# Attention kernel: a new order for VectorE in a batch's first two steps, and ScalarE issuing half of one tile's transfers

## What was changed

In a batch's first unit, steps 0 and 1, VectorE adds the bias to the scores before `low_q` and `low_k` of the next tile, not behind them. In step 0 `early_norms` of the third tile moves from before them to behind them, and the low parts of two x tiles (first batch only) move from behind the bias and q's and k's work to between the two. In a batch's last unit SyncE issues 8 of the last tile's 16 transfers, and ScalarE the other 8, in step 8, right behind `high_att` and ahead of its `high_probs`.

```diff
-            def turn_probs(U, i, first):
+            def turn_probs(U, i, first, last):
...
                     for k in range(BLOCKS):
-                        to, what = block_of(i, a, (a + k) % BLOCKS)
-                        sp.dma_start(to, what).then_inc(probs_back[t % 2], 16)
+                        if not (last and i == TILES - 1 and k >= BLOCKS // 2):
+                            to, what = block_of(i, a, (a + k) % BLOCKS)
+                            sp.dma_start(to, what).then_inc(probs_back[t % 2], 16)
...
+            def send_last_probs(U):
+                t = tile(U, TILES - 1)
+                act.wait_ge(probs_turned, t * G)
+                act.wait_ge(weighed, homes_free(U, TILES - 1))
+                for a in range(BLOCKS):
+                    for k in range(BLOCKS // 2, BLOCKS):
+                        to, what = block_of(TILES - 1, a, (a + k) % BLOCKS)
+                        act.dma_start(to, what).then_inc(probs_back[t % 2], 16)
...
                     if not (first and i <= LAG):
                         high_att(U, i)
+                    if i == TILES:
+                        send_last_probs(U)
...
                     lows = lows[HIGH_SLOTS:]
-                    if first and i == 0:
-                        early_norms(tile(U, 2))
                     if first and i == 1 and U == 0:
                         for t in range(HT + 2, TILES):
                             low_x(0, t)
+                    if first and i < LAG:
+                        between = chunks
                     for k in range(ahead, between):
                         bias(U, i, k)
+                    if first and i == 0 and U == 0:
+                        for t in range(HT, HT + 2):
+                            low_x(0, t)
...
                     for k in range(between, chunks):
                         bias(U, i, k)
-                    if first and i == 0 and U == 0:
-                        for t in range(HT, HT + 2):
-                            low_x(0, t)
+                    if first and i == 0:
+                        early_norms(tile(U, 2))
```

More of the change, by code:

```diff
@@ L335, in attention @@
                         rec_away(U, i)
-                        turn_probs(U, i, first)
+                        turn_probs(U, i, first, last)
                         if last and i == TILES - 1:
```

## The computation

```python
# x: (2, 1024, 512), 32 query heads, 8 kv heads, head size 128, all float32
x = L0_attn_x
xn = _layernorm(x, axis=-1)
# attention of xn
q, k = _rmsnorm(q, q_norm_w), _rmsnorm(k, k_norm_w)
scores = jnp.einsum('bkgqd,bksd->bkgqs', qg, k) / math.sqrt(HD)
bias = jnp.where(rel > 0, NEG_INF, slopes[:, :, None, None] * rel)   # causal, ALiBi
attn = jax.nn.softmax(scores + bias[None], axis=-1)
out = jnp.einsum('bkgqs,bksd->bkgqd', attn, v)
s = out.reshape(b, s, H * HD) @ Wo.T
# gated feed-forward of xn, inner size 1376
g = _silu((_silu(xn @ w_gate.T) * (xn @ w_up.T)) @ w_down.T)
return x + s * g
```

## The kernel as it stood

| what | value |
|---|---|
| median time, 3 runs | 2310.16 us |
| the profiled execution, its time / its span | 2305.63 us / 2303.8 us |
| PE busy | 2193.3 us (95%) |
| DVE busy | 1806.7 us (78%) |
| ACT busy | 1330.2 us (58%) |
| POOL busy | 792.2 us (34%) |
| chain that ended last | PE 85%, DVE 5%, issue 4%, SPq 2%, POOL 2%, ACT 2%, DMA 1% |
| transfers | 278.93 MB, mean 121 GB/s |

### Its profile

How to read it: one execution, slowest core, us unless ns; L and a number is a source line. 1 busy time by engine, 2 the same in 40 slices (tenths; PEclk the granted TensorE clock), 3 DMA queues, 4 the chain that set the end, 5 groups by cost and what they waited for, 6 DMA issues and landing times.

```text
span 2303.8 us, 37079 instructions
## 1 busy us (share of the span) xinstructions
PE 2193.3 (95%) x10928; PEld 1845.2 (80%) x10928; DVE 1806.7 (78%) x3917; ACT 1330.2 (58%) x3700; POOL 792.2 (34%) x2053
## 2 busy tenths in 40 slices
PE   5999999999999999799989999999999999998998
PEld 5888888888888888588877888878888878876887
DVE  5889899999989989723369898989898989896132
ACT  3666666666666666433356666666666666654333
POOL 1424242424242424144514242424242424221443
PEclk8999999999999999999999999999999999999999
DMA  2454556454545454623325555555545555445223
GB/s 97 128 122 122 128 123 126 126 127 125 124 123 128 124 127 123 164 83 133 119 77 127 126 125 127 123 124 126 128 122 127 124 128 122 101 122 137 96 96 110
DMA packets 432682, 278.93 MB, mean 121 GB/s; under 512 B 55520, under 2 KB 416096, under 8 KB 428512
## 3 DMA queue, kind: packets, MB, share of 16 engines
q1 hardware_dynamic: 432480, 276.56, 48.0%
HBM read 119.12 MB, written 6.29 MB: 54 GB/s over the span
## 4 chain that ended last, share of the span: by engine, by line
PE 85%; DVE 5%; issue 4%; SPq 2%; POOL 2%; ACT 2%; DMA 1%; DVEq 0%; ACTq 0%; POOLq 0%
PE out_ps L425 17%; PE out_ps L437 14%; PE score_ps L411 10%; PE even_ps L388 7%; PE qkv_ps L388 6%; PE third_ps L411 5%; PE score_ps L499 5%; PE qkv_ps L499 5%; PE even_ps L389 3%; PE qkv_ps L389 3%; PE even_ps L515 3%; SPq L306 2%; DVE probs L831 1%; PE third_ps L515 1%; PE out_ps L515 1%
## 5 line engine op out<-in xcount | busy, mean ns | idle before, releaser
L845 DVE TENSOR_TENSOR pT_lo<-pT_lo,pT_hi 128x512 fp32r<-128x512 f32 x576 | 380.1, 704 | 95.1 <-ACT pT_hi L595 95.0
L587 ACT ACTIVATE probs<-probs,low_min 128x896 f32<-128x896 f32 (+7 forms) x512 | 394.9, 780 | 97.4 <-DVE low_min L820 95.6
L595 ACT ACTIVATE pT_hi<-pT_lo 128x512 fp32r<-128x512 f32 x576 | 330.7, 622 | 173.5 <-PE out_ps L425 119.9
L831 DVE STREAM_TRANSPOSE probs<-probs 128x896 f32<-128x896 f32 (+7 forms) x512 | 373.9, 753 | 0.7
L1045 POOL TENSOR_SCALAR rs_x<-sq_sum 128x5 f32<-128x5 f32 x122 | 33.6, 275 | 901.2 <-ACT natural L563 898.6
L425 PE MATMUL out_ps<-pT_hi,kv_hi 128*128 128x512 f32 x576 | 236.6, 411 | 50.0 <-issue 45.8
L600 ACT ACTIVATE attT_hi<-att 128x512 fp32r<-128x512 f32 x128 | 81.0, 632 | 328.6 <-DVE att L852 328.6
L425 PE MATMUL out_ps<-pT_hi,kv_lo 128*128 128x512 f32 x576 | 225.9, 392 | 0.0
L425 PE MATMUL out_ps<-pT_lo,kv_hi 128*128 128x512 f32 x576 | 225.5, 392 | 0.0
L437 PE MATMUL out_ps<-o_hi,attT_hi 128*128 128x512 f32 x512 | 213.1, 416 | 9.3 <-DVE attT_lo L859 9.3
L820 DVE CUSTOM_DVE_ANT_0 probs<-score_ps,rel_sb,slope 128x384 f32<-128x384 f32 (+5 forms) x352 | 203.7, 589 | 1.9 <-PE score_ps L411 1.1
(11 more groups left out here) (203 smaller groups left out, 6052.1 us busy)
## 6 DMA issues: line engine op xcount, KB each, us to landing
qkv_raw<-w_ffn_dram SPq DMA_DIRECT2D x44, 768.0 KB, 4.3
att<-rec_out_at SPq DMA_DIRECT2D x128, 256.0 KB, 5.1
pT_lo<-probs SPq DMA_DIRECT2D x256, 128.0 KB, 3.6
pT_lo<-probs SPq DMA_DIRECT2D x256, 112.0 KB, 3.6
pT_lo<-probs SPq DMA_DIRECT2D x256, 96.0 KB, 3.1
qkv_raw<-w_qkv_dram SPq DMA_DIRECT2D x15, 1536.0 KB, 6.5
pT_lo<-probs SPq DMA_DIRECT2D x256, 80.0 KB, 2.6
o_raw<-w_o_dram SPq DMA_DIRECT2D x16, 1024.0 KB, 5.5
```

What stands on the lines that cost most here:

```text
L587: act.activation(row, row, ACT.Exp, scale=-1.0, bias=low_min[:, i % 2, h, HEAD_CHUNKS[i] - 1:HEAD_CHUNKS[i]], accum_out=row_sum[:, i % 2, ...
L595: act.activation(pT_hi[:, (U * TURNS + n) % HIGH_SLOTS, :], home(i, j).bitcast(F32), ACT.Copy).then_inc(probs_high, 1)
L831: dve.transpose(row, row).then_inc(probs_turned, 1)
L845: dve.tensor_tensor(out=home(i, j), in0=home(i, j).bitcast(F32), in1=pT_hi[:, (U * TURNS + n) % HIGH_SLOTS, :].bitcast(F32), op=ALU.subtra ...
```

## Timing with the edit

The edit cost 0.55% of the run time.

| | before | after |
|---|---|---|
| median time, 6 runs each | 2308.05 us | 2320.45 us (2317.33 to 2322.75) |
| ratio to before | | 1.0055, 95% interval 1.0045 to 1.0065 |
| span of the profiled execution | 2303.8 us | 2320.9 us |

A forecast was written before the change was run, and what follows sets the result against it. The prediction took TensorE to bound the kernel as a whole. It summed 2310.2 - 1.7 (second batch's start) + 3.6 (both ends of attention) = 2312.1 us and predicted 2312 us, range 2305 to 2318 us.

The forecast's parts named there:

- The chain: End of attention, both batches: ScalarE's issues delay high parts, low parts, VectorE's addition to y and TensorE's weighing, 1.8 us per batch.
- the term for issuing: End of attention: eight transfers take ScalarE the same 5.23 us as SyncE, so y is added at 965.1, not 963.26.
- the sum of 3.6 us for both batches: End of attention, twice: TensorE's next weighing waits for the addition to y, 1.8 us lost per batch.
- The start of the second batch: With bias first, exponentials start at about 1184.7, 1.7 us earlier, and through SyncE's gapless queue this should reach the end.
- The start of the first batch: Steps 0 and 1: x tiles between bias and q's work, low_q and low_k ahead of transposes; nothing gained, nothing lost.
- The rival: Both ends: ScalarE issues in a small part of SyncE's time, no loss there, about 2306.8 us; no chance of its own.

## Afterwards

### Why the prediction was wrong

The main cause: in each batch's last kv group ScalarE issues 8 transfers ahead of the high parts of the next tile to be weighed (tile 6), and while it does, the high parts, VectorE's low parts, VectorE's addition to y and TensorE's weighing all stand still. As SyncE issued its own half at the same time, this took ScalarE 8.45 us and not the 5.2 us forecast, and behind the longer wait TensorE ran part of the weighing at its lower clock. That cost 14.2 us in the profiled execution (6.7 us in the first batch and 7.5 us in the second). The prediction had 3.6 us for it, and 1.9 us in all. With this part of the change alone the kernel took 2324.79 us against 2308.46 us; with the same 8 transfers issued behind four of those high parts it took 2310.71 us. The whole change took 2320.45 us against 2308.05 us.

- **The chain was right.** The prediction said that ScalarE's issuing would hold back the high parts, the low parts and the addition to y, that the weighing of tile 6 waits for that addition, and that the earlier arrival of the last tile's probabilities brings nothing. The trace shows the first links, with TensorE idle for 5.77 us and released by the addition to y. The last one holds too, though the probabilities came 2.1 us sooner and not "some 5 us" (SyncE's last issue ended 9.48 us after the scaling of tile 5's attention, before 11.55 us): from the first feed-forward weight to the second batch's first projection it is 197.8 us before and after. It is 197.7 us also in the kernel where SyncE issued its eight only after ScalarE's had landed, with that last issue ending 15.94 us after the scaling.
- **The step that failed first is the term for issuing.** Eight transfers issued by ScalarE were priced at the 5.23 us that they take SyncE, which made the addition to y 1.8 us late. That held only for ScalarE issuing alone: 5.47 us for the eight, and the addition 1.8 us late, in a kernel where SyncE held its own eight back. In the changed kernel both engines issued at once: ScalarE needed 8.45 us for eight, SyncE 2.97 and 4.87 us for its two fours, and the addition was 4.8 us late. In the second batch it was 5.7 us late; there it had had less to wait for TensorE before (2.29 us, not 3.13 us), so that even issuing alone made it 2.7 us late. Over 9.2 us (957.65 to 966.89) the pair issued 16 transfers and one other, where SyncE alone had needed 11.3 us (955.92 to 967.23) for the same: splitting took 2 us off, not half. The Trainium skill, DMA: Bandwidth & Descriptors, section "Issuing engines are not separate DMA queues", says that transfers issued from several engines run on the same DMA engines and interleave, and that issuing from several at once saves only the sequencer's time for issuing; here it saved 2 of 11.3 us of issuing. In the stretches compared here the transfers did not move faster either: the DMA engines carried 191 GB/s while both issued (960 to 964 us) and 199 GB/s with SyncE alone (958 to 962 us in the kernel before). What inside the chip the two queues wait for, the runs don't show. ScalarE's first two issues were not slowed (0.71 and 0.63 us, with SyncE beside them); the six behind them took longer (0.70 to 1.46 us).
- **A term was missing: TensorE's clock.** After the gap of 5.77 us the weighing ran partly at the lower level (granted clock 0.71 in 970 to 978 us, against 1.00 before) and took 1.9 us more; 1.9 us in the second batch, where the clock was 0.61 (2112 to 2120 us). Where ScalarE issued alone, in 5.47 us, and the gap was 3.06 us, the clock was 0.79 there and the loss 3.3 us at the end of the first batch's attention, of which 1.8 us had been forecast, and 4.5 us at the second's. That kernel was 9.2 us slower than before in all. So even if the issuing had taken about the time it was priced at, the sum of 3.6 us for both batches would have been too low.
- **The start of the second batch was about right.** A gain of 1.7 us was forecast from exponentials that follow the table load at once; the exponentials came 1.7 us and SyncE's queue 1.9 us earlier relative to the batch, and the transfer of the reciprocals too. The profiled execution gave 1.3 us of it back to the lower clock about 1227 us, where six matmuls took 2.90 us instead of 1.63 us. The kernel with the transfers alone, with the old start, shows a lower clock there as well (0.72 in 1230 to 1236 us), so it isn't tied to the new order; the profiled execution before had been spared it (1.00 in 1218 to 1224 us). So how much of the gain reaches the end can't be told from these two traces.
- **The start of the first batch** was taken as nothing. There, q's and k's low parts behind the bias made TensorE wait 1.45 us for the next projection in step 1, a wait that the kernel before did not have. Both starts alone took 2308.15 us against 2308.46 us, ratio 1.0000 (0.9989 to 1.0011): no loss of 12 us comes from there. What each start brings to the whole time stays open, as it lies within that interval of 2.5 us to either side.
- **The rival was the wrong way round.** The strongest case named was that ScalarE issues more cheaply than SyncE. (It also counted the start's gain of 1.7 us in each batch, where the forecast itself had given the first batch none.) That it might be dearer while SyncE issues too was not weighed, and the range ended at 2318 us.

### What to carry to other kernels

Issuing a transfer occupies the in-order queue of the engine that does it, here 0.65 to 0.69 us each with one queue issuing, and 1.1 to 1.4 us on average on ScalarE with SyncE issuing too; on an engine with compute work, write the issues ahead of a stretch where that engine is idle anyway, and look at what stands behind them down to the busiest engine. ScalarE idled for 6 us behind its next four instructions, and writing the issues there took 14 of the 16 us away. Price issues on a second queue by whether the first one is issuing at the same moment, and when a change lengthens TensorE's idle time, look whether the matmuls behind it run slower: here a gap of 0.83 us was followed by a granted clock of 1.00, one of 3.06 us by 0.79 and one of 5.77 us by 0.71.

### What was not expected of the hardware

- Two queues issuing strided transfers of 32 partitions at once made each other slower: 8 issues from ScalarE took 8.45, 8.47 and 8.72 us with SyncE issuing beside them, 5.47 us without. Single ones took between 0.63 and 1.46 us in the kernel after, and 0.62 to 0.73 us alone (ns min/median/max, for the kernel after and for the one where SyncE waits):

```profile
L610 ACTq DMA_DIRECT2D pT_lo<-probs x8: 627/1035/1458, 958.2 to 965.3; - x8
...
L613 ACTq DMA_DIRECT2D pT_lo<-probs x8: 625/640/727, 956.9 to 961.7; - x8
```

- The slowing came once the transfers themselves ran, and a second queue did not make them run faster. These windows show the kernel before with SyncE issuing alone, then the kernel after with both (the last two columns are DMA share and GB/s). That the DMA engines hold up the issues is argued from this and not shown: SyncE by itself issued at 0.61 to 0.62 us each with the engines as busy.

```profile
958.00:962.00 4.00, 4.00 (x10) 3.13 (x11) 2.13 (x4) 1.08 (x3) 0.00 (x0) 0.50 0.89 199
```

```profile
960.00:964.00 4.00, 4.00 (x11) 3.04 (x11) 0.00 (x0) 0.00 (x0) 0.00 (x0) 0.50 0.94 191
```

- With four activations ahead of them in the order, the first issues still ran beside ScalarE's arithmetic: the timeline of the kernel with the issues behind the high parts has the first one at 956.42 us, ahead of the first high part. So on ScalarE the order written did not hold between an issue and the activations ahead of it; in the changed kernel, where the issues stand first, the activations behind them did wait (7.99 us).

```profile
956.42 0.70 ACTq L610 DMA_DIRECT2D pT_lo<-probs  x1
956.55 1.13 ACT L596 ACTIVATE pT_hi<-pT_lo 128x512 fp32r<-128x512 f32 x2
```
